# A vision block of tokeniser, linear attention and ternary feed-forward on eight cores: five edits and a new order of work

### What is the reference?

```python
y = depthwise_conv3x3(x) + conv_b                    # x: (4, 64, 64, 64)
y = gelu(einsum('bhwc,vc->bhwv', y, proj_w) + proj_b)        # 64 -> 256 channels
h = y * rsqrt(mean(y * y) + 1e-4) * norm_w
q, k, v = (layernorm(h) @ W + b for W, b in (q, k, v))       # 16 heads of 16
q, k = softmax(q, axis=-1), softmax(k, axis=-1)              # over the 16 of a head
context = einsum('bhnd,bhne->bhde', k, v)
d_inv = 1 / (q * k.sum(tokens)).sum(-1)
h = h + (einsum('bhnd,bhde->bhne', q, context) * d_inv + q) @ Wo + bo
f = gelu(layer_norm(layernorm(h)) @ ternary(w1).T + b1)      # 256 -> 1024
h = h + layer_norm(f) @ ternary(w2).T + b2                   # 1024 -> 256
```

### What does the change do?

Five edits, and a new order of nearly every engine's list.

1. **Products.** `WARM` goes from 20 to 0. In blocks 2 to 4 TensorE does four taps instead of three, and VectorE five instead of six. VectorE's taps now read and write the PSUM bank, and only the last writes `conv` in SBUF; TensorE's taps of the next block therefore wait for VectorE's last tap instead of its first.
2. **Variances.** `variance_z` and `variance_h2` are gone from VectorE. `power_z` does it in two more small GpSimd instructions with two waits between, `power_h2` with one more wait.
3. **Residual.** `weigh_h` moves from GpSimd (8 instructions of 128x512) to ScalarE (16 of 128x256).
4. **Broadcasts.** `norm_w` and the last weight rows are loaded as single rows on ScalarE's queue, spread to 128 partitions by three products with a row of ones (`spread_rows`) and copied out by ScalarE (`take_rows`). bo and b2 are one load.
5. **Query sums.** `kv` gets 8 more columns per half (`CC = P + 2 * HH`) that hold the head mask, so `attend` also gives each head's sum of exponentials. The query part of `head_sums`, `invert_sums` and `normalise` is gone; the transposed q is not normalised (the factor cancels in the division), `invert_den` inverts 32 columns instead of 16, and `normalise_q` (GpSimd) scales q only for `add_q`.

```diff
-PE_TAPS = (0, 9, 3, 3, 3)
+PE_TAPS = (0, 9, 4, 4, 4)
-WARM = 20
+WARM = 0
-    CC = P + HH
+    CC = P + 2 * HH
...
-                load(norm_bc, broadcast(0), "norm_in")
-                load(w_last, last_in.to_broadcast([P, 3 * D]), "wqk_in")
+                    act.dma_start(norm_row, bc_in[:, 0:D]).then_inc(S["norm_in"], 16)
+                    act.dma_start(last_row, last_in).then_inc(S["norm_in"], 16)
...
+                def spread_rows(k, free, count):
+                    pe.wait_ge(S["row_done"], 1)
+                    pe.wait_ge(S["norm_in"], 32)
+                    need(pe, S[free], count)
+                    if k == 0:
+                        mm(psX[0][:, 0:D], one_row[:], norm_row, start=True, stop=True, skip_group_check=True)
+                        ins = mm(psX[0][:, D:2 * D], one_row[:], last_row[:, 2 * D:3 * D], start=False, stop=True, skip_group_check=True)
+                    else:
+                        ins = mm(psK[0][:], one_row[:], last_row[:, 0:2 * D], start=True, stop=True)
...
-                            pe.wait_ge(S["conv_step"], vector_done(used[-1], 0))
+                            pe.wait_ge(S["conv_step"], vector_done(used[-1], vector_taps(used[-1]) - 1))
...
-                        pe.wait_ge(S["q_done"], 2 * m + 2)
+                        pe.wait_ge(S["exp_done"], GA + m + 1)
...
+                    for u in range(2):
+                        ins = fn(z_own[:, 2 * a + u, :], z_own[:, 2 * a + u, :], ACT.Copy, scale=rms[:, a, u:u + 1])
...
-                    pool.wait_ge(S["varA_done"], a + 1)
+                    pool.wait_ge(S["normA_step"], 2 * a + 2)
+                    pool.wait_ge(S["epsA_done"], a + 1)
+                    ts(smA[:, a, 2, :], mvA[:, a % 2, :, 1], 1.0 / (XS * XS), None, ALU.mult).then_inc(S["varA_done"], 1)
                     ts(smA[:, a, 4, :], mvA[:, a % 2, :, 0], -1.0, None, ALU.mult)
+                    pool.wait_ge(S["varA_done"], 2 * a + 1)
+                    tt(smA[:, a, 1, :], smA[:, a, 1, :], smA[:, a, 2, :], ALU.add).then_inc(S["varA_done"], 1)
+                    pool.wait_ge(S["varA_done"], 2 * a + 2)
...
+                def normalise_q(m, j):
+                    pool.wait_ge(S["rden_done"], T * m + 2 * j + 2)
+                    pool.wait_ge(S["qT_done"], 2 * m + 2)
...
-                        stt(acc, win, cols[:, TAPS + k:TAPS + k + 1], acc, ALU.mult, ALU.add).then_inc(S["conv_step"], 1)
+                    dst = acc if k == vector_taps(b) - 1 else part
+                        stt(dst, win, cols[:, TAPS + k:TAPS + k + 1], part, ALU.mult, ALU.add).then_inc(S["conv_step"], 1)
...
-                nc.vector.reciprocal(rden[:, t, :, :], ps[:, :, P:CC]).then_inc(S["rden_done"], 1)
+                    nc.vector.reciprocal(rden[:, :, t, :, :], ps[:, :, P:CC].rearrange("p h (k n) -> p k h n", k=2)).then_inc(S["rden_done"], 1)
```

More of the change, by code:

```diff
@@ L564, in _ @@
                 keys_tokens(7, 1)
[L565 to L573 removed]
+                logits(9, 0, "shift_done", 17)
@@ L574, in _ @@
+                transpose_m("xTlo_done", 15)
+                logits(9, 1, "shift_done", 18)
+                context("xTlo_done", 16)
+                transpose_q(0, 0, "mT_out", 1)
+                transpose_q(0, 1, "kv_ready", 1)
+                fold_b1(0, "tot_out", 1)
+                attend(0, 0, "shift_done", 19)
+                attend(0, 1, "shift_done", 20)
+                transpose_q(1, 0, "qT_out", 1)
                 attend(0, 2, "num_done", 1)
                 attend(0, 3, "num_done", 2)
-                transpose_q(1, 1, "kv_ready", 1)
@@ L1387, in _ @@
                 means_g(2)
+                residual(3)
                 mean_square_g(2)
@@ L1656, in _ @@
                 stats_z(0, 0)
-                stats_z(0, 1)
-                gather_z(0)
-                variance_z(0)
                 convolve(2, 0)
@@ L1676, in _ @@
-                variance_z(1)
-                convolve(3, 4)
-                stats_z(2, 0)
-                convolve(3, 5)
-                stats_z(2, 1)
+                convolve(3, 1)
+                convolve(3, 2)
+                convolve(3, 3)
+                convolve(3, 4)
+                low_xT(0, 0)
+                low_xT(0, 1)
+                stats_z(2, 1)
+                gather_z(2)
+                split_weights()
+                stats_z(3, 0)
                 convolve(4, 0)
-                gather_z(2)
@@ L1683, in _ @@
                 convolve(4, 1)
+                convolve(4, 2)
+                convolve(4, 3)
+                stats_z(3, 1)
                 top(0, 0)
-                convolve(4, 2)
-                variance_z(2)
-                convolve(4, 3)
-                stats_z(3, 0)
+                low_xT(1, 0)
+                top(0, 1)
+                convolve(4, 4)
                 shift(0, 0)
-                stats_z(3, 1)
-                compare()
-                top(0, 1)
-                low_xT(1, 0)
@@ L1694, in _ @@
                 gather_z(3)
+                low_xT(1, 1)
+                stats_z(4, 0)
                 shift(0, 1)
-                variance_z(3)
-                low_xT(1, 1)
-                convolve(4, 4)
-                under(0)
+                stats_z(4, 1)
+                low_xT(2, 0)
                 top(1, 0)
-                convolve(4, 5)
+                low_xT(2, 1)
                 shift(1, 0)
                 top(1, 1)
-                low_xT(2, 0)
+                gather_z(4)
@@ L1705, in _ @@
                 shift(1, 1)
-                low_xT(2, 1)
-                ternary(0)
                 head_sums(0)
                 invert_sums(0)
-                stats_z(4, 0)
-                stats_z(4, 1)
                 top(2, 0)
-                gather_z(4)
-                variance_z(4)
-                head_sums(1)
                 stats_z(5, 0)
-                invert_sums(1)
+                top(2, 1)
                 shift(2, 0)
-                top(2, 1)
+                shift(2, 1)
@@ L1720, in _ @@
                 low_xT(3, 0)
                 stats_z(5, 1)
-                shift(2, 1)
+                low_xT(3, 1)
                 gather_z(5)
-                low_xT(3, 1)
-                variance_z(5)
-                under(1)
+                head_sums(1)
+                invert_sums(1)
                 head_sums(2)
+                top(3, 0)
                 invert_sums(2)
-                stats_z(6, 0)
-                top(3, 0)
-                stats_z(6, 1)
+                top(3, 1)
```

876 lines of the change are left out of this document (435 added, 441 removed).

### What did one profiled run look like?

The page is one execution under the profiler, slowest core; times in us unless marked ns, Lnnn a source line. Parts: engine busy times, 40 slices in busy tenths (PEclk is TensorE's granted clock), DMA queues, the critical chain, the costliest instruction groups (busy, mean ns, idle before and its releaser), DMA issues. The chain is left out here.

```text
span 235.8 us, 4292 instructions; the slowest of 8 cores (233.0 to 235.8 us)
## 1 busy us (share of the span) xinstructions
PE 210.7 (89%) x1438; PEld 162.0 (69%) x1438; DVE 200.1 (85%) x408; ACT 150.5 (64%) x349; POOL 142.4 (60%) x197
## 2 busy tenths in 40 slices
PE   7994598696799999999999999999998999999990
PEld 5641256375677888888887776778876877777780
DVE  2737979997999999998878998996999897986675
ACT  4345467979898766111233138788876889889850
POOL 5359945586769986797996781783239146244030
PEclk9997759799999999999999999999999999999997
DMA  6899200000000000000000000000000200020014
GB/s 133 137 248 337 122 3 4 0 0 3 0 0 3 1 1 3 0 0 3 0 0 0 3 0 1 3 1 0 3 1 0 92 1 3 0 90 3 0 44 136
DMA packets 4536, 8.13 MB, mean 34 GB/s; under 512 B 545, under 2 KB 3106, under 8 KB 4258
## 3 DMA queue, kind: packets, MB, share of 16 engines
q1 hardware_dynamic: 4368, 7.84, 11.7%
q10 hardware_dynamic: 146, 0.02, 0.0%
HBM read 5.75 MB, written 2.10 MB: 33 GB/s over the span
## 5 line engine op out<-in xcount | busy, mean ns | idle before, releaser
L460 PE MATMUL psP<-w1T,xs 128*128 128x512 f16 x128 | 32.3, 379 | 0.5 <-DVE xs L1603 0.5
L349 PE MATMUL psM<-xs,e_keys 128*128 128x256 f32 x128 | 29.8, 382 | 1.2 <-POOL e_keys L1134 1.2
L1608 DVE SCALAR_TENSOR_TENSOR e_keys<-psX,g2c,xs 128x512 f16<-128x512 f32 x32 | 23.5, 742 | 8.6 <-ACT xs L832 8.6
L478 PE MATMUL psM<-w2T,xs 128*128 128x256 f16 x128 | 29.3, 273 | 0.0
L478 PE MATMUL psM<-w2T,e_keys 128*128 128x256 f16 x128 | 29.3, 272 | 0.0
L349 PEld LDWEIGHTS psM<-xs,e_keys 128*128 128x128 f32 x128 | 23.4, 190 | 5.1 <-POOL e_keys L1134 2.2
L340 PE MATMUL psK<-wqk_hi,xT_hi 128*128 128x256 f16 x96 | 26.2, 273 | 0.7 <-DVE xT_lo L1463 0.7
L832 ACT ACTIVATE xs<-psX,g2c 128x512 f16<-128x512 f32 x32 | 21.5, 685 | 7.9 <-PE psX L468 7.1
L340 PE MATMUL psK<-wqk_lo,xT_hi 128*128 128x256 f16 x96 | 26.2, 273 | 0.0
L340 PE MATMUL psK<-wqk_hi,xT_lo 128*128 128x256 f16 x96 | 26.2, 273 | 0.0
L819 ACT ACTIVATE late<-psP,gelu_scale 128x512 f32<-128x512 f32 x32 | 22.0, 687 | 3.9 <-PE psP L460 3.2
(11 more groups left out here) (167 smaller groups left out, 556.4 us busy)
## 6 DMA issues: line engine op xcount, KB each, us to landing
late<-in_w SPq DMA_DIRECT2D x2, 1024.0 KB, 11.8
out<-y SPq DMA_DIRECT2D x6, 256.0 KB, 2.2
xpad<-in_x SPq DMA_DIRECT2D x3, 264.0 KB, 9.8
late<-in_wqk SPq DMA_DIRECT2D x1, 512.0 KB, 10.8
b_bc<-in_b SPq DMA_DIRECT2D x1, 512.0 KB, 11.5
out<-y SPq DMA_DIRECT2D x4, 128.0 KB, 1.9
bc<-in_bc SPq DMA_DIRECT2D x3, 128.0 KB, 11.7
late<-in_last SPq DMA_DIRECT2D x1, 384.0 KB, 13.5
```

Of the source, the lines that this page charges most:

```text
L349: ins = mm(psM[0][:, h * D:(h + 1) * D], e_keys[:, a % ER, t, h * P:(h + 1) * P], xs[:, a % XR, t, :], start=(a == 0 and t == 0 and h == 0 ...
L460: ins = mm(psP[s % 2][:], xa[:, h, t * P:(t + 1) * P], w1T[:, h, n], start=False, stop=(k == len(parts) - 1), skip_group_check=True)
L478: ins = mm(psM[t // 2][:, (t % 2) * D:(t % 2 + 1) * D], ga[:, c % HB, t * P:(t + 1) * P], w2T[:, c, :], start=(c == 0 and t % 2 == 0 and g ...
L1608: stt(g_lo[:, c % HB, :], psX[c % 2][:], g2c[:, c:c + 1], g_hi[:, c % HB, :], ALU.mult, ALU.subtract).then_inc(S["glo_done"], 1)
```

### How fast was the old version?

| what | us |
|---|---|
| median of 3 runs (lowest, highest) | 237.73 (237.38, 238.74) |
| the profiled execution | 237.49 |
| its span, first to last instruction of the slowest core (core 6) | 235.8 |
| spans of the eight cores | 233.0 to 235.8 |
| mean granted TensorE clock, share of full speed | 0.964 to 0.974 |

### What did the forecast say?

VectorE paces the tokeniser before 81 us, TensorE the rest. From the 235.8 us span, less 8.8 before the milestone, plus 1.2 behind it, 228.2; with 1.7 around the span 229.9, forecast 230.0 us, 226 to 233 (full range 223.5 to 237.5).

### Did it help?

Faster: a run takes 3.8% less time than it did.

The changed kernel takes **228.68 us** (median of 4 runs, 228.53 to 229.20) against 237.62 us on the same chip: ratio 0.962, 95% interval 0.958 to 0.965. Forecast: 230.0 us. The profiled execution spans 227.5 us on its slowest core, against 235.8.

What follows compares the result with a forecast made beforehand.

Steps and rivals of the forecast that it cites:

- Head: Start to VectorE's first tap of block 2: first GELU 3.8 us later at 15.0, that tap at 18.6 instead of 20.32.
- Taps: VectorE's taps before 81 us: 15 at 738 ns in PSUM replace 17.0 us of work, saving 5.9, at least 2.2.
- milestone: End of unit 5's residue, low_xT(5, 1): from 80.8 us to 72 us, a shift of 8.8 us.
- Ternary work moved late: Two under and the first ternary moved behind the end of unit 5's residue: 5.9 us less VectorE work before it.
- GpSimd takes over: From 15 us on: 55.6 us of GpSimd work, 70.6 us without waits; block 3's first tap at 28 us.
- early bound: End of unit 5's residue at 65.8 us: VectorE's 43.5 us of work from 18.6 with the same 3.7 us idle.
- late bound of 78: End of unit 5's residue if taps keep 986 ns (+3.7) and GpSimd's small instructions take the upper price (+3).
- Milestone to the end: After unit 5's residue: +1.2 us on TensorE up to 157 us, 0 from there to the end.
- GpSimd as the bound: Rival at power_z: 1.1 us more per unit puts unit 5's residue at 81 us and the result at 239; chance 0.12.
- A lower clock up to 18.6 us: Rival: sparse taps keep 1.2 GHz until block 2's taps are done; at most 239.5 us, if half 235; chance 0.10.
- a granted clock at 0.5 after 10 us: One of the listed signs that the prediction is wrong: TensorE's granted clock at 0.5 later than 10 us.
- The middle giving it back: Rival at the hand-over from keys to context: under(1) and ternary(1) add 4.6 us, giving 234.6; chance 0.18.

Runs made afterwards that it cites:

- a_warm: The changed kernel with the 20 products on zeros at the start again (WARM = 20): 226.19 us, against 228.68 us for the changed kernel.
- a_taps3: The changed kernel with three taps on TensorE and six on VectorE again for blocks 2 to 4: 229.89 us, against 228.68 us.
- a_sbuf: The changed kernel with VectorE's taps 2 to 5 of blocks 2 to 4 in SBUF again, TensorE still making four: 234.76 us, against 228.68 us.
- a_var: The changed kernel with the variance finished on VectorE again, behind gather_z, without GpSimd's two steps: 231.69 us, against 228.68 us.
- a_tern2: The changed kernel with sums of magnitudes, compare, under(0) and ternary(0) back at 50 to 76 us: 235.04 us, against 228.68 us.
- b_tern: The kernel before with only its ternary work moved late, as in the change: 246.26 us, against 237.6 us.
- a_warm_fill: The changed kernel with WARM = 20 and 12 products on zeros in TensorE's first gap, before block 3's taps: 225.15 us, against 228.68 us.
- b_taps: The kernel before with only four taps on TensorE and VectorE's five in PSUM for blocks 2 to 4, old order: 245.29 us, against 237.6 us.
- a_bcast: The changed kernel with norm_w and the last rows loaded as DMA broadcasts again, without row products and ScalarE's copies: 227.26 us, against 228.68 us.
- a_tern: The changed kernel with sums of magnitudes, compare, both under and ternary(0) back at 35 to 65 us: 243.95 us, against 228.68 us.

### Why the forecast held, point by point

- *Head.* First GELU 15.0 forecast, 15.11 measured; VectorE's first tap of block 2 18.6 and 18.87. In part the errors cancel: TensorE's first tap starts 0.6 us later than before (5.67 against 5.07), which the sum did not have, and from it to the first GELU it is 3.3 us longer, not 4.0. The cold start was priced at 1.5 us, and `a_warm` shows 1.55 at the first GELU. **At the end it costs 2.5**: the prediction stopped at the head. Unit 2's GELU is 3.0 us earlier in `a_warm` (24.54 against 27.52), since the lower level behind 21 us is also shorter there, and three of its eight cores do not fall to it at all. Why a start with zeros should do that 20 us later, the runs do not show.
- *Taps.* 738 ns forecast, 754 and 745 measured. The 5.9 us forecast has two halves: three taps fewer on VectorE (3 of 986 ns, 3.0 us) and twelve quicker ones (12 times 248 ns, 3.0 us). `a_taps3` takes back the first and costs 0.5 us at the milestone and 1.2 at the end; `a_sbuf` takes back the second and costs 5.2 us of VectorE's time and 6.1 at the end. So the sum is near, and its halves are not: a tap in SBUF takes 1182 ns on average in the new order, not 986. The reason given, two SBUF inputs meeting GpSimd, is shown. What the sum left out is the bank: TensorE's first tap of block 3 waits for VectorE's last of block 2, which ends at 22.79 us, and that is the gap of 1.5 us. In `a_sbuf`, without that wait, TensorE does this tap at 21.93 us and then stands 1.44 us ahead of unit 2's projection, for the same taps of VectorE; the lower level follows on that core too.
- *`variance_z`.* 2.0 us forecast for this stretch; `a_var` has the milestone 2.4 us later and the end 3.0.
- *Ternary work moved late.* 5.9 us of VectorE forecast, 6.4 by `a_tern2`, which moves only 4.5 of VectorE's but ScalarE's sums (4.2) too; the prediction had left these out, and ScalarE is busy 27.4 of the 29 us from 52 us on. `b_tern` shows that it is no gain by itself.
- **The step that failed: "GpSimd takes over", with block 3's first tap put at 28 us because GpSimd holds it.** That tap came at 31.39, and the chain has TensorE in front of it all the way from 5.67 us. GpSimd waited for unit 2's GELU at 27.52 us, which waited for a projection at the lower clock (L318, 2.08 us where 1.13 is usual). VectorE had the statistics of unit 2 done by 30.2 us and then stood 1.15 us more for TensorE's own taps of block 3, which ended at 31.27. In `a_warm_fill`, with the clock up, that GELU starts at 24.14 and block 3's first tap at 27.24 us. The load was too high as well: GpSimd worked 46.9 us from 15 us to the milestone, where the sum has 55.6.
- *The milestone,* 72 forecast and 72.15 measured, is therefore better than its working, and in part luck: it was set 1.4 us behind a GpSimd load that did not exist. From its first tap of block 2 to the milestone VectorE worked 46.3 us, where the early bound has 43.5, and stood still for 7.0 us, where that bound has 3.7: most of it 3.7 for unit 2's z, 1.2 for TensorE's taps and 1.1 for logits. `a_warm_fill` reaches 68.0, between the forecast and the early bound of 65.8. The late bound of 78 is a small slip: 72 + 3.7 + 3 is 78.7.
- *Block 4's last tap,* 42 forecast, 44.73 measured, 40.57 in `a_warm_fill`: the same late block 3.
- *Milestone to the end.* +1.2 forecast, +0.4 measured. `weigh_h` on ScalarE: 9.5 us forecast, 6.8 measured (499 ns each), hidden as said. A reciprocal of 32 columns: 345 ns forecast, 344 measured.
- *"The two broadcast loads gone were hidden"* held; that their row products cost 1.0 us ahead of the first GELU was in the sum, but not that taking the edit out would win 1.4.
- *The rivals.* GpSimd as the bound: no, 24.7 of 29 us. A lower clock up to 18.6 us: no, block 2's four taps take 3.60 us, as in `a_warm`. But one thing on the prediction's own list of what would show it wrong did come, "a granted clock at 0.5 after 10 us": it reads 0.50 from 23 to 29 us. The mean from 20 to 52 us is still up, 0.89 where it was 0.79. The middle giving it back: not in the new order; in the old one it does (`b_tern`).

Undone one by one, the gaining parts come to 6.1 + 1.2 + 3.0 + 0.9 + 6.4 = 17.6 us and the losing ones to 2.5 + 1.4 = 3.9, so 13.7 against the 8.9 that the change brings. They don't add up; the likely reason, which is not shown, is that each was taken out of an order that was written for all of them. The query sums as columns, `variance_h2` and the new order by itself were not tried, so what the order is worth without the edits stays open.

### What carries over to other kernels?

Read the bound at a milestone and not over the whole span: here what was won or lost before 72 us came through to the end within 0.5 us, and `weigh_h` behind it moved under 1 us. An edit that shortens operations but holds a buffer longer needs the list around it rewritten; without that it was slower here (`b_taps`). Try products on zeros where TensorE would stand still before a dense stretch, as long as nothing waits for them: both places tried here gained.

### What was not expected of the hardware?

- Two-input operations of VectorE (SBUF and SBUF) and GpSimd slow each other: 0.76 to 1.65 and 1.80 us on one side, 1.27 to 1.71 on the other. With one PSUM input on VectorE's side both keep their usual time (754 ns a tap, 1271 ns a weighing).
- A gap of 1.5 us on TensorE at 21.4 us was followed by the lower of the two clock levels from 22.9 to about 29.5 us on the slowest core; 14 products of 0.11 us in its place kept the upper level and cost nothing. Right before the gap TensorE did two products with a single row (1.05 us). The same gap does not always cost the level: in `a_warm` three of eight cores kept it behind 1.5 us, and in `a_bcast`, which has no such row products, one core kept it behind 2.6 us while the other seven lost it.
- About 10 us of ScalarE's and VectorE's work in a bad place cost 15: `a_tern`, with one wait of 6.0 us on TensorE and the low clock behind it.
